# One program for setup, projections and attention, and paired last blocks in the FFN

**Profile.** How to read it: one execution, slowest core, us unless ns; L and a number is a source line. 1 busy time by engine, 2 the same in 40 slices (tenths; PEclk the granted TensorE clock), 3 DMA queues, 4 the chain that set the end, 5 groups by cost and what they waited for, 6 DMA issues and landing times. The chain is left out here.

```text
span 997.2 us, 15277 instructions
## 1 busy us (share of the span) xinstructions
PE 730.2 (73%) x5345; PEld 518.2 (52%) x5345; DVE 488.9 (49%) x1356; ACT 312.8 (31%) x676; POOL 344.7 (35%) x453
## 2 busy tenths in 40 slices
PE   1999902688888895013799999991689989994583
PEld 1655601355556563002355555551688878883472
DVE  2566513477767773777011111101467778753473
ACT  1222201466666663212211111110544434410110
POOL 1000002134334442106344444322434555544165
PEclk9999965799899998555799999995589999987697
DMA  4466377877776421600534534225222221111561
GB/s 128 148 211 210 126 133 115 139 129 150 131 132 138 120 67 44 176 0 21 158 76 95 103 73 76 50 26 164 64 64 64 85 87 43 43 54 60 169 223 67
DMA packets 106668, 103.86 MB, mean 104 GB/s; under 512 B 17404, under 2 KB 102567, under 8 KB 106578
## 3 DMA queue, kind: packets, MB, share of 16 engines
q1 hardware_dynamic: 97344, 86.35, 34.4%
q0 software_dynamic: 9216, 16.43, 7.5%
q10 hardware_dynamic: 36, 0.15, 0.1%
HBM read 60.97 MB, written 42.22 MB: 103 GB/s over the span
## 5 line engine op out<-in xcount | busy, mean ns | idle before, releaser
L647 ACT ACTIVATE probs<-pb,b_key_cols 128x512 f32<-128x512 f32 x128 | 92.6, 777 | 35.3 <-PE pb L705 35.3
L564 DVE TENSOR_REDUCE neg_max<-pb 128x4 f32<-128x512 f32 x128 | 81.6, 679 | 36.8 <-PE pb L693 36.8
L1278 PE MATMUL pd<-w_dn,mid 128*128 128x256 f32 (+1 forms) x384 | 95.5, 395 | 0.8 <-issue 0.8
L1190 POOL DMA_INDIRECT scratch_resid<-y,s_idx x32 | 50.2, 1570 | 110.0 <-DVE y L1228 110.0
L1266 PE MATMUL pd<-gT,w_up 128*128 128x512 f32 (+1 forms) x192 | 87.0, 606 | 0.9 <-DVE gT L1212 0.9
L1278 PEld LDWEIGHTS pd<-w_dn,mid 128*128 128x128 f32 (+1 forms) x384 | 67.6, 189 | 27.0 <-issue 20.3
L1245 ACT ACTIVATE mid<-pd,b_up 128x512 f32<-128x512 f32 (+1 forms) x48 | 32.8, 686 | 132.6 <-PE pd L1266 80.1
L1266 PEld LDWEIGHTS pd<-gT,w_up 128*128 128x128 f32 (+1 forms) x192 | 33.5, 181 | 49.9 <-issue 49.9
L1228 DVE TENSOR_SCALAR y<-pd,gate 128x256 f32<-128x256 f32 x32 | 15.5, 484 | 87.9 <-PE pd L1278 77.7
L1212 DVE COPY gT<-pd 128x512 f32<-128x512 f32 x8 | 5.5, 692 | 90.7 <-PE pd L1255 80.2
L693 PE MATMUL pb<-ks,qs 49*128 49x128 bf16 x512 | 28.0, 235 | 28.9 <-DMA ks<-scratch_mask_row 17.3
(11 more groups left out here) (290 smaller groups left out, 1619.9 us busy)
## 6 DMA issues: line engine op xcount, KB each, us to landing
qs<-scratch_qparts SPq DMA_DIRECT2D x48, 128.0 KB
ks<-scratch_kparts SPq DMA_DIRECT2D x48, 128.0 KB
w_dn<-in_W_down SPq DMA_DIRECT2D x8, 640.0 KB
scratch_slots<-s_zero SPq DMA_DIRECT2D x1, 4160.0 KB, 14.7
g_rows<-scratch_slots SPq DMA_DIRECT2D x8, 520.0 KB
x_in<-in_x SPq DMA_DIRECT2D x8, 512.0 KB
c_in<-in_ctx SPq DMA_DIRECT2D x8, 512.0 KB
scratch_qparts<-parts SPq DMA_DIRECT2D x16, 256.0 KB, 2.3
```

Source lines behind the costliest of these rows:

```text
L564: V.tensor_reduce(neg_max[:, h:h + 4], ps_s[b][:].rearrange("p (h k) -> p h k", h=4), AX.X, ALU.max, negate=True).then_inc(max_s, 1)
L647: A.activation(probs[2 * u + b][:], ps_st[b][:].rearrange("p (h q) -> p h q", h=4), ACT.Exp, bias=key_cols[:, 1, t:t + 1], scale=key_cols[ ...
L1190: pool.indirect_dma_start(out=T["resid"], out_offset=bass.IndirectOffsetOnAxis(ap=S["idx"][:, e, c:c + 1], axis=0), in_=y[e % 2][:, c, :], ...
L1278: ins = nc.tensor.matmul(here(c), mid[e % 2][m][0:n, c * P:(c + 1) * P], w_dn[e % 2][0:n, m, :], start=(m == 0), stop=(m == MT - 1))
```

**Starting point.**

| what | value |
|---|---|
| time, median of 3 runs | 997.93 us (992.56 to 1000.27) |
| profiled execution | 998.96 us, span 997.2 us |
| busy over the span | PE 730.2, DVE 488.9, POOL 344.7, ACT 312.8 us |
| projections, 25 to 125 us | PE busy 95.4 of 100 us, clock 1.00 |
| 130 to 190 us | PE busy 14.4 of 60 us, clock about 0.5 |
| attention, 200 to 360 us | in 210:230 PE 16.57, DVE 14.05, ACT 12.43 of 20 us |
| routing, 400 to 450 us | PE busy 5.9, DVE 39.4 of 50 us |
| FFN, 500 to 640 us | PE busy 140 of 140 us, clock 1.00 |

**Reference program.**

```python
# layer 0
x = x + tanh(g_xattn[0]) * xattn(layernorm(x), ctx, ctx, mask, ...)   # 16 heads of 16, 128 keys
xf = layernorm(x)
Sm = softmax(xf @ Wr + br)                    # 8 experts
G, idx = top_k(Sm.T, n_tok // 8)              # each expert takes 512 tokens
mid = silu(xf[idx] @ W_up[group] + b_up)      # 256 -> 682
x = x + tanh(g_ffn[0]) * scatter_add(idx, G * (mid @ W_down + b_down))
# layer 1: bidirectional attention, then first-choice FFN (not touched)
...
```

**Modification.**

- setup, project_qkv and attention become one function, front, without barriers in between. The first loads are context, x and the key weights; the stacks of the first two quads are loaded while later quads are projected. The last quad's projections are interleaved with the first scores, and scores run three tiles ahead.
- Values stay in SBUF (v_all), and x stays there as the residual (x1); neither goes through DRAM.
- The router's logits are no longer computed from the normalised rows after attention. Wr with its column means taken out is multiplied into Wo and bo (eight further columns), x's own part comes from a small matmul per quad in the projections, and the deviation is divided out in routing. LayerNorm's application and transposes in attention go; rows are stored unnormalised with a scale and a shift per token, and the FFN normalises the gathered rows.
- The FFN's 42-wide block is computed as two halves of 256 tokens at partitions 0 and 64, and the 43-row block of the down matmul in pairs at those partitions. Odd tiles of the output use the transposes' PSUM banks.

```diff
...
+def front(nc, S, T):
 
...
+            sp.dma_start(c_in[0][:], c_t[:, of_quad(0), :]).then_inc(c_in_s[0], 16)
+            sp.dma_start(x1[:, of_quad(0), 0:D], x_t[:, of_quad(0), :]).then_inc(x_in_s[0], 16)
+            weight(wk[:], "Wk", wk_in)
+            column(bias_qk[:, 1, :], "bk", wk_in)
+            weight(wq[:], "Wq", wq_in)
+            column(bias_qk[:, 0, :], "bq", wq_in)
+            weight(wr[:], "Wr", wr_in)
+            weight(wv[:], "Wv", wv_in)
+            sp.dma_start(bias_v[:], T["bv"].partition_broadcast(P)).then_inc(wv_in, 16)
+            load(1)
...
+            for q in range(QUADS - 1):
+                if q + 2 < QUADS:
+                    load(q + 2)
+                store_parts(q)
+                if q == 2:
+                    sp.wait_ge(mask_out, 16)
+                    sp.wait_ge(filled_s, 4)
+                if q in (2, 4):
+                    for half in range(2):
+                        load_queries(q // 2 - 1, half)
+                        load_keys(q // 2 - 1, half)
+            move_max(0)
+            store_parts(QUADS - 1)
...
+                    sp.dma_start(x1_t[:, t - 1:t + 1, :], x1[:, t - 1:t + 1, 0:D]).then_inc(x1_out, 16)
+                    sp.dma_start(rows_t[:, t - 1:t + 1, 0:D], x1[:, t - 1:t + 1, 0:D]).then_inc(x1_out, 16)
...
+            for stack in (qs[0], ks[0], qs[1], ks[1]):
+                G.memset(stack[:], 1.0).then_inc(filled_s, 1)
...
+            def x_logits(q):
+                dve.wait_ge(lg_ps, q + 1)
+                dve.wait_ge(std_s, q + 1)
+                V.tensor_tensor(x1[:, of_quad(q), D:WIDE], ps_lg.rearrange("p (t c) -> p t c", c=SLOTW)[:, :, 0:EXPERTS],
+                                std[q % 2][:].unsqueeze(2).broadcast_to([P, QUAD, EXPERTS]), ALU.mult).then_inc(lg_s, 1)
...
+            def x_router(q):
+                pe.wait_ge(xt_s, 2 * q + 2)
+                pe.wait_ge(mid_s, 2)
+                if q >= 1:
+                    pe.wait_ge(lgT_s, q)
+                for h in range(HALVES):
+                    for t in range(QUAD):
+                        ins = M.matmul(ps_lgT[t * SLOTW:(t + 1) * SLOTW, :], wr_mid[:, h, :], xT[q % 2][:, h, t * P:(t + 1) * P],
+                                       start=(h == 0), stop=(h == HALVES - 1))
...
+            pe.wait_ge(made, 6)
+            turn_keys(0)
+            turn_queries(0)
+            pe.wait_ge(wk_in, 32)
+            keys(0, 0)
+            keys(0, 1)
+            middle()
+            pe.wait_ge(wq_in, 32)
+            for q in range(QUADS - 1):
+                if q:
+                    keys(q, 0)
+                    keys(q, 1)
+                if q == 1:
+                    key_columns()
+                if q == 2:
+                    router_columns()
+                x_router(q)
+                queries(q, 0)
+                queries(q, 1)
+                x_router_back(q)
+                if q == 0:
+                    pe.wait_ge(wv_in, 32)
+                values(q, 0)
+                turn_keys(q + 1)
+                if q < QUADS - 2:
+                    values(q, 1)
+                    turn_queries(q + 1)
+                else:
+                    turn_queries(q + 1)
+                    values(q, 1)
+            q = QUADS - 1
+            x_router(q)
+            x_router_back(q)
+            pe.wait_ge(lg_s, QUADS)
+            scores(0, 0)
+            keys(q, 0)
+            scores(0, 1)
+            keys(q, 1)
+            scores(1, 0)
+            pe.wait_ge(lok_s, 2 * QUADS)
+            max_T(0)
+            queries(q, 0)
+            scores(1, 1)
+            queries(q, 1)
+            scores(2, 0)
+            max_T(1)
+            values(q, 0)
+            scores(2, 1)
+            values(q, 1)
+            pe.wait_ge(loq_s, 2 * QUADS)
...
-                t = s - 2
-                if is_tile(t):
-                    pe.wait_ge(xnT_s, t + 1)
-                    pe.wait_ge(attn_s, min(t + 2, TILES))
-                    for h in range(HALVES):
-                        ins = M.matmul(ps_lg, xnT[:, h, :], wr[:, h, :], start=(h == 0), stop=(h == HALVES - 1))
-                    ins.then_inc(lg_ps, 1)
...
+            nc.gpsimd.memset(small[:], LN_EPS).then_inc(small_s, 1)
+            pool.wait_ge(small_s, 1)
+            nc.gpsimd.tensor_tensor(vareps[:], S["moments"][:, :, 1], small[:], ALU.add).then_inc(ve_s, 1)
+            pool.wait_ge(ve_s, 1)
+            nc.gpsimd.memset(small[:], -0.5).then_inc(small_s, 1)
+            pool.wait_ge(small_s, 2)
+            nc.gpsimd.tensor_tensor(affine[:, :, 0], vareps[:], small[:], ALU.pow).then_inc(rstd_s, 1)
...
+            dve.wait_ge(rstd_s, 1)
+            V.tensor_tensor(logits[:], S["x1"][:, :, D:WIDE], affine[:, :, 0:1].broadcast_to([P, TT, E]), ALU.mult).then_inc(lg_s, 1)
+            dve.wait_ge(lg_s, 1)
+            V.tensor_tensor(logits[:], logits[:], S["br"][:].unsqueeze(1).broadcast_to([P, TT, E]), ALU.add).then_inc(lg_s, 1)
+            V.scalar_tensor_tensor(affine[:, :, 1], S["moments"][:, :, 0], -1.0, affine[:, :, 0], ALU.mult, ALU.mult).then_inc(shift_s, 1)
...
+            def normalise(e):
+                i = e % 2
+                if e >= 2:
+                    dve.wait_ge(t_ps, e - 1)
+                for c in range(ST):
+                    dve.wait_ge(rows_in[i][c], 16 * (e // 2 + 1))
+                    nc.vector.tensor_scalar(xg[i][:, c, :], rows[i][:, c, 0:D], rows[i][:, c, WIDE:WIDE + 1], rows[i][:, c, WIDE + 1:WIDE + 2],
...
+                        w = w_up[e // 2 % 2][:, h, m * P:m * P + n]
+                        if m < MT - 1:
+                            ins = nc.tensor.matmul(ps_u[k % 4][:], w, gT[e % 2][:, h, :], start=(h == 0), stop=(h == HALVES - 1))
+                        else:
+                            for c in (0, 2):
+                                ins = nc.tensor.matmul(ps_u[k % 4][half_of(c, n), 0:CAP // 2], w, gT[e % 2][:, h, c * P:(c + 2) * P],
+                                                       start=(h == 0), stop=(h == HALVES - 1))
...
+                for pair in (0, 1):
+                    if pair == 0 and e:
+                        pe.wait_ge(y_s, (e - 1) * ST + 2)
+                    if pair == 1:
+                        pe.wait_ge(gT_s, min(e + 2, EXPERTS) * 2)
+                        if e:
+                            pe.wait_ge(y_s, e * ST)
+                    for c in (pair, pair + 2):
+                        at = half_of(c, LAST + 1)
+                        nc.tensor.matmul(here(c), mid[e % 2][MT - 1][at, c % 2 * P:(c % 2 + 1) * P], w_dn[e % 2][at, MT - 1, :],
+                                         start=True, stop=False)
+                    for c in (pair, pair + 2):
+                        for m in range(MT - 1):
+                            ins = nc.tensor.matmul(here(c), mid[e % 2][m][:, c * P:(c + 1) * P], w_dn[e % 2][:, m, :],
+                                                   start=False, stop=(m == MT - 2))
+                        ins.then_inc(y_ps, 1)
...
-        setup(nc, S, T)
-        project_qkv(nc, S, T)
-        attention(nc, S, T)
         with ExitStack() as routed:
+            S["x1"] = routed.enter_context(nc.sbuf_tensor("s_x1", [P, TILES, WIDE], F32))
+            front(nc, S, T)
...
```

More of the change, by code:

```diff
@@ L22 @@
 EXPERTS = 8
+TILES = TOKENS // P
+SLOTW = 32
+WIDE = D + EXPERTS
 CAP = TOKENS // EXPERTS
@@ L51, in settle @@
     nc.vector.memset(S["spare"][:], 0.0)
[L54 to L98, removed]
@@ L316 @@
-TILES = TOKENS // P
 STACK = 3 * HD + 1
-SLOTW = 32
 class Step:
@@ new lines, in front @@
+        ident, ident_b, x1 = S["ident"], S["ident_b"], S["x1"]
+        gates = sb("gates", [P, 4])
+        mask_i, mask_add = sb("mask_i", [BATCHES, P], I32), sb("mask_add", [BATCHES, P], BF16)
+        masked, every, floor = sb("b_masked", [BATCHES, P]), sb("b_every", [BATCHES, 1]), sb("b_floor", [BATCHES, 1])
+        by_key, key_cols = sb("b_by_key", [BATCHES, 2, P]), sb("b_key_cols", [P, 2, BATCHES])
+        wq, wk, wv = (sb(n, [P, HALVES, D]) for n in ("wq", "wk", "wv"))
+        bias_qk, bias_v = sb("bias_qk", [P, 2, HALVES]), sb("bias_v", [P, D])
@@ new lines, in front @@
+        ps_lgT, ps_lg = ps[0][:, 0:P], ps[1][:, 0:P]
+        ps_mid, ps_key, ps_ext = ps[1][:, 0:EXPERTS], ps[1][:, 0:2 * BATCHES], ps[1][:, 0:3 * EXPERTS]
+        mask_in, gates_in, made, tanh_s, chain, added_s, mask_out, key_ps, key_s = (sem("pa_" + n) for n in (
+            "mask_in", "gates_in", "made", "tanh", "chain", "added", "mask_out", "key_ps", "key"))
+        wk_in, wq_in, wv_in, wr_in, wo_in, filled_s = (sem("pa_" + n) for n in ("wk", "wq", "wv", "wr", "wo", "filled"))
+        x_in_s, c_in_s = ([sem(f"pa_{n}{i}") for i in range(2)] for n in ("x", "c"))
@@ new lines, in load_queries, with load_keys @@
+                at = half * HALF
+                for i, part in enumerate((0, 0, 1)):
```

(199 more changed lines are left out.)

712 lines of the change are left out of this document (279 added, 433 removed).

**Forecast.** TensorE was taken as busy for some 85% of the tile loop and throughout the FFN. Terms: -10 - 30 - 20 + 10 - 28 - 4 + 5 - 12 = -89, so about 908 us, 872 to 940 in 8 of 10 cases.

**Outcome.** Faster: a run takes 7.0% less time than it did.

The changed kernel takes 925.01 us (median of 10 runs, 921.85 to 929.65) against 995.7 us of the kernel before (10 runs): a ratio of 0.9301, 95% interval 0.9272 to 0.9331. The profiled execution spans 922.4 us against 997.2.

What follows compares the result with a forecast made beforehand.

Steps and rivals of the forecast that it cites:

- the stretch up to the loop: Start to attention's tile loop: TensorE 10 us earlier, 30 and some 20 us of waiting gone, about 10 given back.
- the tile loop of attention: 30 tiles from 182.3 to about 379 us: 6.6 us a tile falls to 5.7, 28 us in all.
- The router matmul and its transposes leaving TensorE: Tile loop: 12.6 and 11.1 us in 24 tiles leave, with overlap about 0.9 us a tile.
- A lead of three tiles: Tile loop: scores three tiles ahead remove some waits on the maxima; no separate size given.
- an earlier start of TensorE: Kernel start: context and key weights come first, so TensorE starts about 10 us before its former 20.42 us.
- the gap before the first scores: Before the loop: the 30 us from 126 to 156 go, as the last quad overlaps the first scores.
- the slow second tile: Before the loop: some 20 of the 26 us up to the second tile's shifted scores at 182.29 go.
- the term of what is given back: Up to the loop: each quad's small router matmul and GpSimd's stack fill may cost about 10 us.
- Waits in the merged queues: Projections, outside the sum: engines wait for each other in every quad, 15 us instead of 13, plus 16.
- the way to a slower kernel: Whole kernel: queue waits, late stack loads, no loop or FFN gain; about 1005 us, chance of slower 0.02.
- pairing the narrow blocks: FFN: narrow blocks cost about 28 us of real time; paired they take nearly half, minus 12 us.
- Tail and routing: After the loop: tail without LayerNorm minus 4 us; routing's reciprocal root and VectorE steps plus 5 us.

Runs made afterwards that it cites:

- run 3: Not a label: words of "a run 3 us over the median", the profiled run of the unchanged kernel before (median 995.7 us).

**Why the prediction was right in its sum and wrong in two of its terms.**

The prediction was 908 us with a range of 872 to 940; 925.0 was measured. That the sum came within 17 us (14 by the two spans) is in part luck. One term, the stretch up to the loop, fell 37 us short; the loop, the FFN and the two unchanged stages brought 11, 6 and 6 us more than forecast and made up for 23 of them.

- **The main cause of the gain is the tile loop of attention, and it was put too low.** The forecast was 6.6 to 5.7 us a tile, 28 us; measured were 6.54 to 5.25, 38.9 of the 74.8 us between the two profiled spans. The router matmul and its transposes leaving TensorE were put at about 0.9 us a tile, the whole of the fall, with waits named besides. They hold for a third of the gain: with just that work put back on the changed kernel, a tile took 0.46 us more and the kernel 13.4. The rest is waits of TensorE, and time at a lower clock behind them, that went. A lead of three tiles, which the prediction named for the waits, is worth little in the changed kernel: with a lead of two it took 927.0 us instead of 925.0. What it would be worth with the chain and the loads still there was not run. What made the waits are the LayerNorm chain through GpSimd and VectorE, and the loads of values and residual rows beside the small transfer of the row maxima. On a base with short lead and TensorE's work put back (941.5 us), the chain put back cost 20.8 us and the loads 27.8, each by itself enough to bring the loop near its old pace (6.50 and 6.75 us a tile against 6.54). By the paces of single tiles in the kernel before (6.12 us where no transfer held it up, 12.7 us more in 12 of 30 tiles) and in that base (5.76), the 38.9 us are some 15 of TensorE's work, 11 of the chain and 13 of the loads. That is an estimate, and smaller for chain and loads than putting each back cost. The loads that were put back stand among stack loads spread over four tiles, not two as before, and ScalarE's copy of the transposed rows was not put back.

- **The stretch up to the loop was put far too high.** The forecast had 10 us from an earlier start of TensorE and 50 from the gap before the first scores and the slow second tile, less 10 given back by small router matmuls and GpSimd's fill: 50 in all. The second tile's shifted scores moved from 182.29 to 169.44 us, 12.9. TensorE started 15.5 us earlier and the gap closed; the step that failed is the term of what is given back: net of the rest it came to 47 us where 10 were put. The projections stood still for 28.6 us and ran some 7 us slower behind the stalls, at a granted clock of 0.70 to 0.77. Two causes are shown. GpSimd's fill of four stacks held one VectorE normalisation for 10.77 us, and with it the mask and, behind the mask's transfer, the third quad's load; without the fill the kernel took 912.7 us. And the loads of x for two quads were issued behind the stack loads, and VectorE could use them only 12.6 and 10.7 us after that; issued ahead of them, the kernel took 906.5 us. With both changes it took 893.7 us, and the second tile's scores started at 134.75 us, where the forecast would have had them near 132. The fill was named in the prediction, in one figure of 10 us with the router matmuls and without a word on what it would hold up. Waits in the merged queues were named too, outside the sum, as the way to a slower kernel: 2 us more in every quad, 16 in all, and stack loads that come late. What came were stalls of 8.7 and 7.4 us in two quads, because the stack loads were early enough to stand in front of x.

- **The FFN: the right mechanism, with the size off.** 12 us were forecast for pairing the narrow blocks, which would take nearly half the time; 18.3 came. The narrow blocks' 22.3 and 15.3 us of recorded durations were cut to 28 us of real time because durations overlap. By the starts of their neighbours they cost 4.86 us an expert (2.92 in the down matmuls, 1.94 in the up ones), 39 us in all, so the recorded sum was no overestimate. Paired they cost 2.26 us an expert. With the pairing alone undone the kernel took 938.2 us, 13.2 more, near the forecast. By the starts, the rest of the FFN's gain goes with the narrow blocks of two tiles standing together, which the forecast did not have; no run undoes that alone.

- **Tail and routing** were forecast at -4 and +5 us; together they moved by +1.5.

- **The two stages without a change** took 6.2 us less in the profiled run, which no term had. It isn't explained: from TensorE's first operation in them to the end it is 305.2 us in the profile of the kernel before and 298.4 to 301.8 in those of all ten kernels after it. There is one profile of the kernel before, of a run 3 us over the median, so scatter is not excluded.

**What to carry to other kernels.**

When stages are merged, list for each in-order queue what now stands ahead of the item that the bound engine needs next: here two reordered loads were worth 18.5 us. Keep large GpSimd fills away from VectorE's normalisations (`tensor_scalar` from SBUF to SBUF) on the critical path, or make the constants by transfer: here that was worth 12.3 us. In a pipelined loop, look at the pace tile by tile: here one trace then showed apart what every tile pays (work, a chain through engines) and what only some pay (transfers). Put back one by one, work, chain and loads cost 13.4, 20.8 and 27.8 us, more together than the 38.9 that the loop gained, so the price of one part depends on what else is in the loop.

**What the runs showed of the hardware.**

- A VectorE tensor_scalar of 128x256 f32 that takes 0.40 us took 10.77 us while GpSimd ran fills of 3.51 us back to back; it ended just after the last of them (30.77 against 30.62 us), not between two. Two VectorE operations with an operand in PSUM took their usual 0.75 us beside the first fill. The Trainium skill's page SBUF — State Buffer, section Who interferes with whom, says that VectorE in its two-port modes and GpSimd share a port pair, and that whoever issues first holds it for the whole instruction while the other fully blocks. The trace agrees in the blocking, and shows it lasting over several instructions of GpSimd; in which mode the instruction ran it doesn't show.
- Loads of 512 KB landed 4.7 us (context) or 9.0 (x) after their issue in the median; one of x reached VectorE 12.6 us after its issue behind 14 calls for the stacks (79.84 to 92.43). The Trainium skill's page DMA: Bandwidth & Descriptors, section Queues, rings and completion order, has descriptors consumed in ring order on each DMA engine; the trace agrees in that with x issued ahead of the stacks TensorE's two stalls went from 8.71 and 7.40 us to 0.47 and 2.11.
- A 43-row matmul (256 columns, one record) between full ones cost 0.37 us (2.92 for 8), against 0.22 for a full one, 0.26 where two tiles' narrow ones stand together and 0.16 paired. The Trainium skill's page TensorEngine Tiling (Array Packing), section Key Properties, says that a change of the tiling mode drains TensorE; fewer changes being cheaper fits that, but no run here isolates a change.
- With the loads put back in the loop, waits of TensorE on the maxima's transfer came with a granted clock of 0.77 to 0.97 in the stretches between 200 and 300 us, between the levels of 1.2 and 2.4 GHz, where the base without these waits had 1.00. Behind such a wait eight matmuls of shifted scores took 0.61 us instead of 0.40. The waits themselves are 14.1 of the 28.6 us by which the 30 tiles got longer, so a part of the 27.8 us is clock; how much was not measured apart. In the kernel before it was 0.83 to 0.95 from 260 to 320 us.
